# W0 loaded anew for each batch into a ring of six slots shared with mask, sum and both parts

## The chip, the cores and the metric

The kernel runs on one core of one Trainium2 chip. The metric is the device time of one launch in microseconds (us). The core's engines run side by side, each through its own instructions in order: TensorE (PE in the profile), VectorE (DVE), ScalarE (ACT), GpSimd (POOL) and SyncE (SP), which here only issues loads. They wait for each other through semaphores.

## The reference, cut to what matters

Eight batches of 256 rows go through two layers of width 1024. The first has a weight matrix of its own for each batch, made of W0, of the batch's coefficient and of its mask of zeros and ones (here all ones). The second adds a low-rank term that is chosen for each batch.

```python
def _L0_cond_ref(hidden_states, W, b, coeff, mask):
    output = jnp.einsum('bsi,oi->bso', hidden_states, W) + b
    sign = (2 * mask - 1).astype(hidden_states.dtype)
    diff = jnp.einsum('bsi,bio->bso', hidden_states, sign)
    return output + diff * coeff[:, None, None]

def _L1_cond_ref(x, adapter_mapping, W, b, lora_As, lora_Bs):
    base_out = jnp.einsum('bti,oi->bto', x, W) + b
    A = lora_As[adapter_mapping]
    Bm = lora_Bs[adapter_mapping]
    lora_h = jnp.einsum('bti,bir->btr', x, A)
    lora_out = jnp.einsum('btr,bro->bto', lora_h, Bm)
    return base_out + lora_out * 2.0

x = x + _L0_cond_ref(x, L0_cond_W, L0_cond_b, condB_coeff, mask)
x = x + _L1_cond_ref(x, itok, L1_cond_W, L1_cond_b, lora_As, lora_Bs)
```

## The kernel before

**Layer 0.** For each batch the weight is W0 + 1 on the diagonal (the residual) + coeff * (2 * mask - 1). It is made in eight units of 128 x 1024 numbers. In batch 0 a unit is one block of 128 input rows; from batch 1 on it is two blocks of rows by half of the columns: units 0 to 3 are the first half of the columns, units 4 to 7 the second (`unit`). VectorE makes the sum W0 + 2 coeff mask (`weights_sum`, L680), written over the mask in its slot of `ring`. ScalarE makes the high part in the TensorE's reduced format (`weights_high`, L499), VectorE the rest as low part (`weights_low`, L688). `step(b, k)` is `weights_sum(b, k + 1)` and then `weights_low(b, k)`. `ring`, `wc_hi` and `wc_lo` have four slots each (RING = 4). W0 lies whole in `w0_t`: it is loaded once, and GpSimd adds the diagonal once, block by block (L264).

**x and y.** x is loaded in four groups of 256 KB into `x_raw` (L216), as soon as VectorE has split the batch before it. ScalarE writes the high part of a group into `x_two` (`x_high`, L511), VectorE the low part (`x_low`, L704). TensorE multiplies high by high and low together (L347) and low by high (L353) into PSUM. The result y is added up and split in the same way: `y_copy` (ScalarE, L526), `y_sum` (VectorE, L721), `y_high` (ScalarE, L535), `y_low` (VectorE, L727), each once for the first half of the columns and once for the second.

**Layer 1.** W1 and lora_a lie side by side, also as two parts; the products stand on L385, in three column groups for each of two row blocks. The first group has 16 columns of h = y A. They are scaled and split by ScalarE and VectorE (`h_high`, L540; `h_low`, L733), turned by TensorE (`turn_h`, L420), copied (`h_copy`) and multiplied by `b_stack` (`close_group`, L429). GpSimd makes the low part of lora_a (`lora_a_low`, L274) and, over `b_stack`, that of lora_b (`lora_b_low`, L280).

**Order.** Each engine's order is written out by hand. TensorE does for each batch b: first half of layer 0 (units 0 to 3), the last group of batch b - 1 (`layer1_last`), second half of layer 0 (units 4 to 7), then `layer1(b)`: row block 0, groups 0 to 2 with the first four blocks of y, groups 0 and 1 with the last four, `turn_h(b, 0)`, the rest. VectorE and ScalarE prepare the weights and x of batch b + 1 in between. After `y_low(b, 3)` VectorE has the four `x_low(b + 1, g)` and then `h_low(b, 0)`; ScalarE after `y_high(b, 3)` the four `x_high(b + 1, g)` and then `h_high(b, 0)`. SyncE issues all loads in one order; it waits for `wc_lo_done` before a mask goes into a slot that was used.

## Time and profile before

| | us |
|---|---|
| median of three runs | 392.32 |
| lowest, highest | 391.76, 392.57 |
| the profiled execution | 392.74 |
| its span, first to last instruction | 390.9 |
| TensorE busy in it | 382.0 |
| VectorE, ScalarE, GpSimd busy | 245.9, 178.1, 49.7 |

The profiled execution's time is 1.8 us more than its span, which is what lies around the instructions. A row of the time order has start, duration, engine, line, operation, tiles out <- in, shape and count; in brackets stands the idle time of the engine before it and what ended it. Several instructions of one kind in a row are one line, whose duration runs from the first start to the last end. The matmul ends are modelled, so a busy TensorE means that it had work, not that it was at its peak.

### The profile page before, as it was taken

The numbers are of one execution on the slowest core, as the hardware profiler recorded it, in microseconds if no ns is written. First come the engines' busy times: TensorE is split into PE (matmuls) and PEld (weight loads), VectorE is DVE, ScalarE is ACT, GpSimd is POOL, SyncE is SP. The second block draws the span as 40 slices with busy tenths as digits, with TensorE's granted clock in tenths as the row PEclk, the third lists the DMA queues.
The fourth block names the chain that finished last, engine by engine and source line by source line (L and its number), as shares of the span: only waits on it lengthen the run. The fifth ranks groups of instructions, "written<-read, shape, count | busy, mean of one in ns | idle before, by whom it ended". The sixth has DMA issues, their size and how long they took to land.

```text
span 390.9 us, 5982 instructions
## 1 busy us (share of the span) xinstructions
PE 382.0 (98%) x2334; PEld 359.1 (92%) x2334; DVE 245.9 (63%) x299; ACT 178.1 (46%) x313; POOL 49.7 (13%) x44
## 2 busy tenths in 40 slices
PE   8879999999999999999999999999999999999997
PEld 8879998998989999989999899899998999998996
DVE  3978989997177932788437981579617794281200
ACT  3546946656155622556235651464515563252221
POOL 2235910020003000030000300012000300002000
DMA  8999817873544633544526436164253562001011
GB/s 288 409 397 364 305 48 223 293 219 108 195 115 161 190 81 135 162 147 157 171 60 196 150 104 216 59 215 140 65 202 111 167 186 106 6 2 54 2 54 55
DMA packets 28078, 61.76 MB, mean 158 GB/s; under 512 B 2554, under 2 KB 3730, under 8 KB 28050
## 3 DMA queue, kind: packets, MB, share of 16 engines
q1 hardware_dynamic: 25232, 52.70, 41.6%
q10 hardware_dynamic: 2754, 8.66, 5.6%
q8 instruction: 19, 0.31, 0.3%
q14 instruction: 9, 0.07, 0.1%
q0 software_dynamic: 64, 0.01, 0.0%
HBM read 52.97 MB, written 8.39 MB: 157 GB/s over the span
## 4 chain that ended last, share of the span: by engine, by line
PE 83%; DVE 6%; DMA 4%; issue 3%; ACT 2%; SPq 1%; ACTq 0%; DVEq 0%
PE z_ps L385 43%; PE y_ps L347 23%; PE y_ps L353 12%; DMA ring<-in_mask 4%; DVE ring L680 3%; PE y_ps L385 2%; PE z_ps L429 2%; DVE wc_lo L688 2%; ACT wc_hi L499 1%; PE y_ps L317 1%; PE y_ps L327 1%; DVE y_two L727 0%; PE t_ps L420 0%; DVE y_raw L721 0%; ACT z_rows L552 0%
## 5 line engine op out<-in xcount | busy, mean ns | idle before, releaser
L385 PE MATMUL z_ps<-w_hi,y_two 128*128 128x344 f32 (+1 forms) x736 | 184.0, 323 | 1.3 <-DVE y_two L727 0.7
L385 PEld LDWEIGHTS z_ps<-w_hi,y_two 128*128 128x128 f32 x736 | 129.5, 188 | 3.0 <-DVE y_two L727 1.0
L347 PE MATMUL y_ps<-x_two,wc_hi 128*128 128x512 f32 x448 | 127.5, 395 | 0.0
L688 DVE SCALAR_TENSOR_TENSOR wc_lo<-ring,coeff_neg,wc_hi 128x1024 fp32r<-128x1024 f32 (+1 forms) x67 | 92.5, 1381 | 47.3 <-ACT wc_hi L499 46.5
L385 PE MATMUL z_ps<-w_lo,y_two 128*128 128x344 f32 (+1 forms) x368 | 118.3, 321 | 0.0
L499 ACT ACTIVATE wc_hi<-ring,coeff_neg 128x1024 fp32r<-128x1024 f32 (+1 forms) x67 | 74.6, 1115 | 71.5 <-PE y_ps L353 37.3
L680 DVE SCALAR_TENSOR_TENSOR ring<-ring,coeff_two,w_t 128x1024 f32<-128x1024 int32 (+1 forms) x67 | 86.6, 1301 | 8.2 <-DMA ring<-in_mask 7.3
L347 PEld LDWEIGHTS y_ps<-x_two,wc_hi 128*128 128x128 f32 x448 | 78.1, 189 | 10.9
L353 PEld LDWEIGHTS y_ps<-x_two,wc_lo 128*128 128x128 f32 x448 | 70.9, 189 | 8.4
L353 PE MATMUL y_ps<-x_two,wc_lo 128*128 128x256 f32 x448 | 78.2, 281 | 0.0
L385 PEld LDWEIGHTS z_ps<-w_lo,y_two 128*128 128x128 f32 x368 | 69.3, 188 | 0.0
L280 POOL TENSOR_TENSOR b_stack<-b_raw,b_stack 32x1024 fp32r<-32x1024 f32 x8 | 27.5, 3435 | 119.3 <-ACT b_stack L570 119.3
L733 DVE SCALAR_TENSOR_TENSOR h_rows<-z_ps,h_rows 128x16 fp32r<-128x16 f32 x30 | 3.8, 170 | 55.2 <-ACT h_rows L540 55.2
L552 ACT ACTIVATE z_rows<-z_ps 128x344 f32<-128x344 f32 (+1 forms) x46 | 19.2, 452 | 25.3 <-PE z_ps L429 25.3
L535 ACT ACTIVATE y_two<-y_raw 128x512 fp32r<-128x512 f32 x28 | 16.9, 628 | 24.2 <-PE z_ps L429 14.9
L526 ACT ACTIVATE y_raw<-y_ps,cols_all 128x256 f32<-128x256 f32 x56 | 22.0, 473 | 10.7 <-PE y_ps L353 10.7
L721 DVE TENSOR_TENSOR y_raw<-y_ps,y_raw 128x256 f32<-128x256 f32 x56 | 19.9, 414 | 9.1 <-ACT y_raw L526 9.1
L727 DVE TENSOR_TENSOR y_two<-y_raw,y_two 128x512 fp32r<-128x512 f32 x28 | 18.5, 691 | 11.3 <-ACT y_two L535 11.0
L274 POOL TENSOR_TENSOR w_lo<-a_raw,w_hi 128x128 fp32r<-128x128 f32 x8 | 4.8, 603 | 162.5 <-ACT w_hi L565 162.5
L540 ACT ACTIVATE h_rows<-z_ps 128x16 fp32r<-128x16 f32 x30 | 3.9, 181 | 45.9 <-PE z_ps L385 45.9
L704 DVE TENSOR_TENSOR x_two<-x_raw,x_two 128x512 fp32r<-128x512 f32 x32 | 20.7, 693 | 0.1
L511 ACT ACTIVATE x_two<-x_raw 128x512 fp32r<-128x512 f32 x32 | 17.8, 620 | 5.2 <-DMA x_raw<-in_x 5.2
(49 smaller groups left out, 182.3 us busy)
## 6 DMA issues: line engine op xcount, KB each, us to landing
ring<-in_mask SPq DMA_DIRECT2D x63, 512.0 KB, 4.4
x_raw<-in_x SPq DMA_DIRECT2D x31, 256.0 KB, 6.3
out<-z_rows ACTq DMA_DIRECT2D x15, 512.0 KB, 3.2
w_raw<-in_w SPq DMA_DIRECT2D x8, 512.0 KB, 10.3
w_t<-in_w SPq DMA_DIRECT2D x7, 512.0 KB, 9.3
b_raw<-in_lora_b SPq DMA_DIRECT2D x8, 256.0 KB, 3.6
w_t<-in_w SPq DMA_DIRECT2D x2, 256.0 KB, 3.7
ring<-in_mask SPq DMA_DIRECT2D x2, 256.0 KB, 4.8
```

The lines of the kernel that those rows point to most:

```text
L280: pool.tensor_tensor(b_stack[2 * R:LR, :], b_raw[2 * R:LR, :], b_stack[2 * R:LR, :].bitcast(F32), ALU.subtract).then_inc(lora_lo_done, 1)
L347: pe.matmul(y_ps[o % HT][:, 0:2 * T], w, x_two[:, k, :, :], start=(k == 0), stop=False, skip_group_check=True)
L353: ins = pe.matmul(y_ps[o % HT][:, 0:T], w, x_two[:, k, 0, :], start=False, stop=(k == KT - 1), skip_group_check=True)
L385: ins = pe.matmul(z_bank(b, s, g)[:, 0:EDGES[g + 1] - EDGES[g]], ys[:, k, s * P:(s + 1) * P], w[:, k, EDGES[g]:EDGES[g + 1]], start=(k == ...
L499: act.activation(wc_hi[:, k % RING, lo:hi], sums[:, e % RING, lo:hi], ACT.Identity, bias=coeff_neg[:, b:b + 1]).then_inc(wc_hi_done, 1)
L526: act.activation(y_raw[:, o, :], y_ps[o % HT][:, T:2 * T], ACT.Identity, bias=b0_cols[:, o:o + 1]).then_inc(y_copied, 1)
L552: act.activation(z_rows[:, s, EDGES[g] + lo - R:EDGES[g + 1] - R], z_bank(b, s, g)[:, lo:EDGES[g + 1] - EDGES[g]], ACT.Copy).then_inc(z_do ...
L680: dve.scalar_tensor_tensor(out=to, in0=of, scalar=coeff_two[:, b:b + 1], in1=w, op0=ALU.mult, op1=ALU.add).then_inc(sum_done, 1)
L688: dve.scalar_tensor_tensor(out=wc_lo[:, k % RING, lo:hi], in0=sums[:, mask_entry(b, k) % RING, lo:hi], scalar=coeff_neg[:, b:b + 1], in1=w ...
L704: dve.tensor_tensor(x_two[:, PAIR * g:PAIR * (g + 1), 1, :], x_raw[:, PAIR * g:PAIR * (g + 1), :], x_two[:, PAIR * g:PAIR * (g + 1), 0, :] ...
L721: dve.tensor_tensor(y_raw[:, o, :], y_ps[o % HT][:, 0:T], y_raw[:, o, :], ALU.add).then_inc(y_sum_done, 1)
L727: dve.tensor_tensor(y_two[:, 1, ks, :], y_raw[:, ks, :], y_two[:, 0, ks, :].bitcast(F32), ALU.subtract).then_inc(y_lo_done, 1)
```

## The change

W0 no longer stays on chip. `ring` now has six slots of two planes: plane 0 takes W0 and then the high part in its place, plane 1 the mask, then the sum, then the low part. W0's unit is loaded for each batch beside the mask's, into a slot that TensorE has read to the end (`block_read`), and GpSimd adds the diagonal in each batch to the units 0, 1, 6 and 7, in two instructions each. x lands in the second half of `x_two`, where `x_low` then writes over it, so that x of batch b can be issued only when TensorE has ended layer 0 of batch b - 1. The orders of SyncE, GpSimd, ScalarE and VectorE are changed for it. TensorE's order and its products are the same. The core of the diff, in the order SyncE, GpSimd, ScalarE (from batch 1 on), VectorE (from batch 1 on; in batch 1 its first loop is as before):

```diff
-RING = 4
+RING = 6
-        w0_t = sb("w0_t", [P, KT, D], F32)
-        ring = sb("ring", [P, RING, D], I32)
-        sums = ring[:].bitcast(F32)
-        wc_hi = sb("wc_hi", [P, RING, D], F32R)
-        wc_lo = sb("wc_lo", [P, RING, D], F32R)
-        x_raw = sb("x_raw", [P, KT, T], F32)
+        wc_hi, wc_lo = ring[:, 0], ring[:, 1]
+        w0_at, sums, mask_at = ring_raw[:, 0], ring_raw[:, 1], ring_raw[:, 1].bitcast(I32)
+        x_raw = x_both[:, :, 1, :]
...
-            def load_mask(b, k):
-                e = mask_entry(b, k)
+            def load_weights(b, k):
+                e = entry(b, k)
                 if e >= RING:
-                    sp.wait_ge(wc_lo_done, parts(0, e - RING))
+                    block_read(sp, b, k - RING)
...
+                    sp.dma_start(slot(w0_at, e), w0_u[:, ks, cols]).then_inc(w0_in[e % RING], 16)
+                    sp.dma_start(slot(mask_at, e), mask_u[b][:, ks, cols]).then_inc(ring_in[e % RING], 16)
...
             def load_x(b, g):
-                need(sp, x_lo_done, XG * (b - 1) + g + 1)
+                if b > 0:
+                    block_read(sp, b - 1, KT - 1)
...
             for b in range(1, NB):
+                for u in range(HT):
+                    load_weights(b, u)
                 for g in range(XG):
                     load_x(b, g)
-                for k in range(RING):
-                    load_mask(b, k)
+                for u in range(HT, RING):
+                    load_weights(b, u)
                 load_lora(b)
-                for k in range(RING, KT):
-                    load_mask(b, k)
+                for u in range(RING, KT):
+                    load_weights(b, u)
...
+                    for i in range(PAIR):
+                        at = (PAIR * k + i) % HT * P
+                        blk = slot(w0_at, e)[:, i, at:at + P]
+                        ins = pool.tensor_tensor(blk, blk, ident[:], ALU.add)
+                    ins.then_inc(w0_diag, 1)
...
+            w0_diagonal(1, 0)
+            w0_diagonal(1, 1)
             lora_b_low(0)
             for b in range(1, NB):
                 lora_a_low(b)
+                w0_diagonal(b, KT - 2)
+                w0_diagonal(b, KT - 1)
                 lora_b_low(b)
+                if b + 1 < NB:
+                    pool.wait_ge(lora_lo_done, 2 * (b + 1))
+                    w0_diagonal(b + 1, 0)
+                    w0_diagonal(b + 1, 1)
...
-                for u in range(HT, KT):
+                for u in range(HT if b == 1 else RING, KT):
...
                 if b + 1 < NB:
-                    for u in range(HT - 1):
+                    for u in range(PAIR):
                         weights_high(b + 1, u)
                 for o in range(HT, KT):
                     y_copy(b, o)
                 y_high(b, 2)
                 y_high(b, 3)
                 if b + 1 < NB:
+                    weights_high(b + 1, PAIR)
                     for g in range(XG):
                         x_high(b + 1, g)
                 h_high(b, 0)
...
+                    weights_sum(b, KT - 2)
+                    weights_low(b, KT - 2)
+                    for o in range(HT):
+                        y_sum(b, o)
+                    weights_sum(b, KT - 1)
+                    weights_low(b, KT - 1)
                 y_low(b, 0)
                 y_low(b, 1)
                 if b + 1 < NB:
                     weights_sum(b + 1, 0)
-                    for u in range(HT - 1):
-                        step(b + 1, u)
+                    step(b + 1, 0)
+                    weights_low(b + 1, 1)
                 for o in range(HT, KT):
                     y_sum(b, o)
                 y_low(b, 2)
                 y_low(b, 3)
                 if b + 1 < NB:
-                    for g in range(XG):
+                    weights_sum(b + 1, PAIR)
+                    x_low(b + 1, 0)
+                    step(b + 1, PAIR)
+                    for g in range(1, XG):
                         x_low(b + 1, g)
                 h_low(b, 0)
                 if b + 1 < NB:
-                    step(b + 1, HT - 1)
+                    for u in range(HT - 1, RING - 1):
+                        step(b + 1, u)
+                    weights_low(b + 1, RING - 1)
                 h_low(b, 1)
```

## Rows read from the trace of the kernel before

**Rows 1.** The page: busy us, share of the span and instructions of each engine.
```profile
PE 382.0 (98%) x2334; PEld 359.1 (92%) x2334; DVE 245.9 (63%) x299; ACT 178.1 (46%) x313; POOL 49.7 (13%) x44
```

**Rows 2.** What TensorE waited for in the whole span: us in total, times, longest.
```profile
PE y_ps L327 <- DVE wc_lo L688: 2.0, 2, 1.3
...
PE z_ps L385 <- DVE y_two L727: 0.7, 1, 0.7
```

**Rows 3.** Stretches (the second is batch 3): busy PE, PEld, DVE, ACT, POOL, then clock, DMA share, GB/s.
```profile
9.77:19.50 9.73, 8.70 (x66) 7.89 (x65) 8.85 (x13) 5.09 (x7) 2.07 (x3) 1.00 1.03 409
197.70:244.30 46.60, 46.60 (x282) 43.68 (x281) 29.77 (x36) 21.37 (x39) 3.96 (x2) 1.00 0.47 143
```

**Rows 4.** TensorE in order of time, the batch with index 3 (start us, us).
```profile
199.98 0.63 PE L353 MATMUL y_ps<-x_two,wc_lo 128*128 128x256 f32 x4
...
223.97 0.28 PE L353 MATMUL y_ps<-x_two,wc_lo 128*128 128x256 f32 x1
...
229.98 0.33 PE L385 MATMUL z_ps<-w_lo,y_two 128*128 128x352 f32 x1
...
233.65 0.27 PE L420 MATMUL t_ps<-ident,h_rows 128*66 128x128 f32 x1
```

**Rows 5.** VectorE in order of time, the same batch.
```profile
217.56 3.25 DVE L688 SCALAR_TENSOR_TENSOR wc_lo<-ring,coeff_neg,wc_hi 128x1024 fp32r<-128x1024 f32 x1
...
223.13 1.27 DVE L680 SCALAR_TENSOR_TENSOR ring<-ring,coeff_two,w_t 128x1024 f32<-128x1024 int32 x1
...
225.52 1.40 DVE L721 TENSOR_TENSOR y_raw<-y_ps,y_raw 128x256 f32<-128x256 f32 x4
...
228.23 2.49 DVE L704 TENSOR_TENSOR x_two<-x_raw,x_two 128x512 fp32r<-128x512 f32 x4
232.26 0.26 DVE L733 SCALAR_TENSOR_TENSOR h_rows<-z_ps,h_rows 128x16 fp32r<-128x16 f32 x2 [1.53 <-ACT h_rows L540]
```

**Rows 6.** ScalarE in order of time, the same batch.
```profile
213.12 1.15 ACT L535 ACTIVATE y_two<-y_raw 128x512 fp32r<-128x512 f32 x2 [2.49 <-PE z_ps L429]
...
222.10 1.15 ACT L499 ACTIVATE wc_hi<-ring,coeff_neg 128x1024 fp32r<-128x1024 f32 x1 [2.28 <-DVE ring L680]
...
227.50 2.18 ACT L511 ACTIVATE x_two<-x_raw 128x512 fp32r<-128x512 f32 x4
```

**Rows 7.** GpSimd: the low part of lora_b in the batches 1, 3 and 7.
```profile
77.89 2.94 POOL L280 TENSOR_TENSOR b_stack<-b_raw,b_stack 32x1024 fp32r<-32x1024 f32 x1 [16.89 <-ACT b_stack L570]
...
216.23 3.49 POOL L280 TENSOR_TENSOR b_stack<-b_raw,b_stack 32x1024 fp32r<-32x1024 f32 x1 [16.99 <-ACT b_stack L570]
...
355.95 2.39 POOL L280 TENSOR_TENSOR b_stack<-b_raw,b_stack 32x1024 fp32r<-32x1024 f32 x1 [16.99 <-ACT b_stack L570]
```

**Rows 8.** GpSimd in the first 50 us: a block of W0's diagonal, W1's last three.
```profile
25.26 0.46 POOL L264 TENSOR_TENSOR w_t<-w_t,ident 128x128 f32<-128x128 f32 x1 [3.30 <-DMA w_t<-in_w]
...
39.15 3.40 POOL L269 TENSOR_TENSOR w_raw<-w_raw,ident 128x128 f32<-128x128 f32 x3 [0.38 <-DMA w_raw<-in_w]
```

**Rows 9.** Issue to landing: a mask load of batch 3, an x load, an x load at 29 to 31 us.
```profile
DMA to landing us min/median/max: 3.7/4.1/4.7
...
DMA to landing us min/median/max: 5.2/5.4/8.2
...
DMA to landing us min/median/max: 13.2/13.5/13.8
```

**Rows 10.** The end of the first batch: VectorE in order of time.
```profile
52.45 0.26 DVE L733 SCALAR_TENSOR_TENSOR h_rows<-z_ps,h_rows 128x16 fp32r<-128x16 f32 x2 [0.62 <-ACT h_rows L540]
...
55.39 1.28 DVE L688 SCALAR_TENSOR_TENSOR wc_lo<-ring,coeff_neg,wc_hi 128x1024 fp32r<-128x1024 f32 x1
...
62.01 1.27 DVE L688 SCALAR_TENSOR_TENSOR wc_lo<-ring,coeff_neg,wc_hi 128x1024 fp32r<-128x1024 f32 x1
```

**Rows 11.** The same stretch on TensorE.
```profile
54.83 0.27 PE L420 MATMUL t_ps<-ident,h_rows 128*66 128x128 f32 x1
...
57.01 0.63 PE L347 MATMUL y_ps<-x_two,wc_hi 128*128 128x512 f32 x2
```

More of the change, by code:

```diff
@@ L34, in cond_residual_two_layers @@
     HALVED = 3
-    assert PAIR * T == BANK and PAIR == 2 and ST == 2 and XG == 4 and LR == 64 and KT == 2 * RING and NB > 2
+    assert PAIR * T == BANK and PAIR == 2 and ST == 2 and XG == 4 and LR == 64 and HT < RING < KT and NB > 2
     with ExitStack() as ctx:
@@ L86, in cond_residual_two_layers @@
         x_in = [sem(f"x_in{g}") for g in range(XG)]
-        w0_in = [sem(f"w0_in{k}") for k in range(KT)]
+        w0_in = [sem(f"w0_in{j}") for j in range(RING)]
         ring_in = [sem(f"ring_in{j}") for j in range(RING)]
@@ L147, in need, with mask_landed, w0_landed @@
                 eng.wait_ge(s, n)
-        def ring_filled(eng, e):
+        def mask_landed(eng, e):
             eng.wait_ge(ring_in[e % RING], 16 * (e // RING + 1))
+        def w0_landed(eng, e):
+            eng.wait_ge(w0_in[e % RING], 16 * (e // RING + 1))
         def parts(b, k, h=1):
@@ L325, in layer0_low @@
                     ys = first_bank(o)
-                    w = wc_lo[:, k % RING, o * P:(o + 1) * P]
+                    w = wc_lo[:, entry(0, k) % RING, o * P:(o + 1) * P]
                     ins = pe.matmul(ys, w, x_two[:, k, 0, :], start=False, stop=(k == KT - 1), skip_group_check=True)
@@ L350, in unit_low @@
             def unit_low(b, u, k, o):
-                w = slot(wc_lo, u)[:, k % PAIR, (o % HT) * P:(o % HT + 1) * P]
+                w = slot(wc_lo, entry(b, u))[:, k % PAIR, (o % HT) * P:(o % HT + 1) * P]
                 ins = pe.matmul(y_ps[o % HT][:, 0:T], w, x_two[:, k, 0, :], start=False, stop=(k == KT - 1),
@@ L646, in _ @@
                 store(b, 0)
+                if b + 1 < NB:
+                    for u in range(HT, RING):
+                        weights_high(b + 1, u)
                 h_high(b, 1)
@@ L669, in weights_sum @@
                 else:
-                    ring_filled(dve, e)
-                if h == 1:
-                    dve.wait_ge(w0_in[k], 16)
-                elif b == 0:
-                    dve.wait_ge(w0_diag, k + 1)
-                if b == 0:
-                    to, of, w = sums[:, e % RING, lo:hi], ring[:, e % RING, lo:hi], w0_t[:, k, lo:hi]
-                else:
-                    to, of, w = slot(sums, e), slot(ring, e), w0_t[:, unit(k)[0], unit(k)[1]]
-                dve.scalar_tensor_tensor(out=to, in0=of, scalar=coeff_two[:, b:b + 1], in1=w,
+                    mask_landed(dve, e)
+                if h == 1 or not has_diagonal(b, k):
+                    w0_landed(dve, e)
+                else:
+                    dve.wait_ge(w0_diag, diagonals(b, k))
+                dve.scalar_tensor_tensor(out=sums[:, e % RING, lo:hi], in0=mask_at[:, e % RING, lo:hi],
+                                         scalar=coeff_two[:, b:b + 1], in1=w0_at[:, e % RING, lo:hi],
                                          op0=ALU.mult, op1=ALU.add).then_inc(sum_done, 1)
@@ L687, in weights_low @@
                 dve.wait_ge(sum_done, n)
-                dve.scalar_tensor_tensor(out=wc_lo[:, k % RING, lo:hi], in0=sums[:, mask_entry(b, k) % RING, lo:hi],
-                                         scalar=coeff_neg[:, b:b + 1], in1=wc_hi[:, k % RING, lo:hi].bitcast(F32),
+                e = entry(b, k)
+                dve.scalar_tensor_tensor(out=wc_lo[:, e % RING, lo:hi], in0=sums[:, e % RING, lo:hi],
+                                         scalar=coeff_neg[:, b:b + 1], in1=wc_hi[:, e % RING, lo:hi].bitcast(F32),
                                          op0=ALU.add, op1=ALU.subtract).then_inc(wc_lo_done, 1)
@@ L784, in _ @@
             for b in range(1, NB):
-                for u in range(HT, KT):
-                    if u == (HT + 1 if b == 1 else KT - 1):
-                        for o in range(HT):
-                            y_sum(b, o)
-                    step(b, u)
+                if b == 1:
+                    for u in range(HT, KT):
+                        if u == HT + 1:
+                            for o in range(HT):
+                                y_sum(b, o)
+                        step(b, u)
+                else:
+                    weights_sum(b, KT - 2)
+                    weights_low(b, KT - 2)
+                    for o in range(HT):
+                        y_sum(b, o)
+                    weights_sum(b, KT - 1)
+                    weights_low(b, KT - 1)
                 y_low(b, 0)
```

63 lines of the change are left out of this document (37 added, 26 removed).

## The prediction

> **What bounds the kernel now.** I read first the page's busy times [rows 1], then what TensorE waited for [rows 2], then the table of stretches [rows 3], and at last the time order of one batch on each engine [rows 4 to 7]. The page shows TensorE busy in 382.0 of 390.9 us. The view of waits shows that nearly all of its waiting lies before 37 us; after that only 0.7 us stand, in batch 1, behind `y_low`. [...] So from batch 1 on the kernel is a chain of matmuls without a gap. The change doesn't touch the products, so it can win only in the first 37 us, and it loses every microsecond by which a helper engine comes later than TensorE asks. The work below is therefore a search for what now comes last in front of a TensorE wait. I take batch 3 as the pattern: layer 0 begins at 197.7, ends at 224.2, `turn_h(3, 0)` is reached at 233.65 [rows 3, 4].
>
> **Parts that cost nothing in batches 2 to 7.** W0's extra 4.2 MB for each batch: the stretch moved 143 GB/s, and 4.2 MB in 46.6 us are 90 GB/s more, against 409 GB/s that the DMA did in a full stretch [rows 3]. The slots: the first unit of batch 3 is read at 200.6 [rows 4], its loads for unit 6 are issued at about 200.7 and 201.1, and a mask lands 4.7 us after its issue at the latest [rows 9], 205.8. TensorE wants that unit at 218.5. x in the place of `x_two`: x of batch 4 can be issued when layer 0 has ended, from 224.3, the fourth group at 225.7 after four issues of about 0.47 us; by 5.4 us from issue to landing it is there at 231, by 8.2 us at 233.9 [rows 9]. That is in time for ScalarE as computed below. The pieces of x are half as long; from the rows I can give no price, I take 0 and at most the 1.3 us of the rival below.
>
> **GpSimd's diagonal.** Four instructions of 0.46 us [rows 8] come before `weights_sum(4, 0)` and `(4, 1)`, and they stand behind `lora_b_low(3)`. Step by step, in batch 3's clock: the sum of unit 6 starts at 205.9, high part 207.2 to 208.3, low part to 209.6, `y_copy` from 208.3, the four `y_sum` to 211.0, the sum of unit 7 to 212.2, its high part to 213.4. ScalarE's `y_high` thus starts at 213.4 instead of 213.12 [rows 6]. Before, `lora_b_low` started 3.11 us behind it, at 216.23 [rows 6, 7]; now 216.5. It took 3.49 us beside VectorE and 2.39 us in batch 7, where VectorE was idle [rows 7]; a low part of VectorE that started at 217.56 took 3.25 us and ended 1.1 us after it [rows 5]: the two engines hold each other up. VectorE is idle here after the change (`y_low(3, 1)` ends at 215.9 and the next sum waits for the diagonal), so I take 2.39: 218.9. Two blocks: 219.8. The third block starts at once and ends at 220.25, and only then `weights_sum(4, 0)` runs, to 221.5; the fourth block to 221.95.
>
> **VectorE's order.** A sum or a low part follows the one before it after 1.20 us (223.13 to 225.52 for two), the four `y_sum` and two `y_low` take 2.71 us (225.52 to 228.23), four `x_low` 2.49, spacing 0.61 [rows 5]; a high part on ScalarE takes 1.15, four `x_high` 2.18, spacing 0.54 [rows 6]. From 222.0: sum (4, 1) to 223.2, low (4, 0) to 224.4, low (4, 1) to 225.7 (its high part runs 223.3 to 224.4). So `y_sum` begins at 225.7 where it began at 225.52: the later start is paid for by one sum and one low part that moved behind. `y_low(3, 2)` is there at 227.8, TensorE wants it at 229.8 [rows 4], no wait. VectorE is through with it at 228.4.
>
> Now what moved behind. Before, the four `x_low` and then `h_low(3, 0)` followed; `h_low` ended at 232.52, 1.1 us before TensorE reached `turn_h` at 233.65, and it had itself waited 1.53 us for h [rows 4, 5]. After the change: sum (4, 2) 228.4 to 229.65; high part on ScalarE 229.75 to 230.85, and only behind it `x_high(4, 0)`, to 231.45 (x has landed); VectorE idle for 1.85 us, then `x_low(4, 0)` 231.5 to 232.1, sum (4, 3) to 233.3, low (4, 2) to 234.5, three `x_low` to 236.35, `h_low(3, 0)` to 236.6. TensorE waits in order at `turn_h`, until 236.7. That is 3.05 us in each of the batches 2 to 6, five of them: 15.3 us. Batch 7 prepares nothing and has no such wait. What is late next: `h_low(3, 1)` comes behind sum (4, 4), low (4, 3), sum (4, 5), low (4, 4) and (4, 5), some 1 us before the second `turn_h`, if that is 3.05 us later too; nothing more.
>
> The ends: if GpSimd's blocks don't stop VectorE and the sums start when the second block is done, `y_sum` starts 0.9 earlier, and ScalarE's 0.3 fall away: 1.9 us a batch. If `lora_b_low` takes its 3.49 us all the same, 4.15.
>
> **Batch 1.** Its first part is as before. `lora_b_low(1)` started 20.9 us after layer 0 of the batch (77.89 against 57.01) [rows 7, 11], against 18.8 in the pattern (216.5 against 197.7). So everything there is 2.0 us later: 5.05 us, of which the 0.7 us in front of `y_low` was already waited [rows 2]: 4.4 us, from 3.4 to 5.8.
>
> **The start.** In batch 0 the loads stand in the same order as before, at 409 GB/s and DMA share 1.03 [rows 3]. That x loads issued at 29 to 31 us landed 13.5 us later [rows 9] shows a queue that is long; earlier issues of the last two units don't bring them in sooner. I take 0, at best 2 us for the two waits on `wc_lo` of 2.0 us in rows 2. But behind W1, whose last block was there at about 41.7 us [rows 8], now come eight loads of 512 KB for batch 1 and then x: 4.19 MB at 409 GB/s to 52.0, x 1.05 MB to 54.5. ScalarE has the four `x_high(1, g)` ahead of `h_high(0, 0)`: to 55.2, `h_high` and `h_low` to 55.7. TensorE was at `turn_h(0, 0)` at 54.83 [rows 11], `h_low` was done at 52.71 [rows 10]: 0.9 us. Then ScalarE's high part of unit 0 ends at 56.9; VectorE has `x_low(1, 1)` and sum (1, 1) to 57.7 and low (1, 0) from 57.7 to 59.0, where it was at 55.39 [rows 10]; TensorE wants it 0.5 us after the start of the batch, at 58.4: 0.6 us. VectorE then works without a gap and is 2.3 us later than before, which costs some 0.4 us more at unit 2. Together 1.9 us, from 0.3 (a third of a load's time sooner) to 3.5.
>
> [...]
>
> **The sum.** 15.3 + 4.4 + 1.9 = 21.6 us on the profiled execution's 392.74 (span 390.9 and 1.8 around it), 414.3; it lies 0.4 over the median of 392.32, so 413.9. With all low ends 9.5 + 3.4 + 0.3 - 2.0 = 11.2, 403.5; with all high ends 20.8 + 5.8 + 3.5 = 30.1, 422.4.
>
> **Rivals.** *TensorE's clock falls in the new waits.* All rows show 1.00, and the longest wait among them is 1.3 us [rows 2, 3]; the waits here are 3 to 5 us, so the rows neither show nor exclude it. [...]
>
> *x comes too late.* x of the next batch is now issued only at the end of layer 0. It holds `h_low` up only if the fourth group lands after 235.2, 9.5 us after its issue; 8.2 was the longest in the pattern [rows 9]. At twice the median, 10.8 us, it costs 1.3 us in each of six batches, 8 us: 422.
>
> *VectorE is in time, and the kernel is faster.* The place is `turn_h`; the point is that `h_low` ends by 233.6, 3.05 us sooner than worked out. Then the six waits are gone, the 0.7 us of batch 1 too (its sum no longer sits behind GpSimd in front of `y_sum`), and the two waits of the start of 2.0 us: with half of that kept, 392.3 - 0.7 - 1.0 = 390.6. Against it: six instructions and a round trip to ScalarE stand in the order of VectorE ahead of `h_low`, 8.2 us between `y_low` and `h_low`, and none is optional. Only if the waits exactly cancel is it within 0.2%.
>
> **How the numbers follow.** A measurement of this kernel tells about 0.2% (0.8 us) from no change. Forecast (wait at `turn_h`) 0.80; clock 0.07; x late 0.07; in time and faster 0.04; in time, no difference 0.02. Likeliest: 413.9. Range: the forecast's own ends weighed a little inwards at the bottom, since not all low ends come together, and outwards at the top for the two slow rivals, 405 to 423. Faster 0.04, same 0.02, slower 0.94.
>
> **What would show it.** In the changed kernel's waits of TensorE: the first line is L420's successor (the transpose of h) <- VectorE's h_rows, six times, 3 us in five and 5 in one, and about 1 us in batch 0. In VectorE's time order of a batch: one idle place in front of `x_low(b + 1, 0)`, released by ScalarE's x_two, of about 1.8 us, and one in front of `weights_sum(b + 1, 0)`, released by GpSimd's diagonal, of about 4 us. The stretch of a batch is 49.6 us with TensorE 46.6 busy. The prediction is wrong if `y_low(b, 2)` or a weight's unit holds TensorE instead, if batch 2 to 6 take 46.6 us, if the granted clock shows less than 1.00 after a wait, or if the first batch ends sooner than 57.0 us.

## The result, and the profile after

| | before | after |
|---|---|---|
| median of the runs, us | 392.2 | 426.13 |
| lowest, highest | 391.76, 392.57 | 425.54, 429.74 |
| ratio, 95% interval | | 1.0885, 1.0824 to 1.0946 |
| profiled execution, its span | 392.74, 390.9 | 429.74, 427.7 |

The change costs 33.9 us, where 21.7 were forecast. The sign, the place and, from batch 2 on, the size of the waits were right; the time lies above the range, which ended at 423. The profiled execution is the slowest of the four, 3.6 us over the median, so its parts add up to 36.8 us of span.

One word on the names of the batches. Batch 0 begins at 7.7 us before the change, batch 1 at 57.0, batch 2 at 104.5, batch 3 at 151.1 and batch 4 at 197.7. So what the rows, and the prediction with them, call batch 3 is batch 4 by this count. The batches 2 to 6 are alike to 0.01 us there, so no number of the forecast hangs on it. Below, the batches have their own numbers.

The page after has TensorE 13.9 us busier with the same 2334 matmuls, and a row that goes with it: its granted clock, in tenths, is below full in nine of the forty slices (the busy time before is in rows 1).

```profile
span 427.7 us, 6068 instructions
...
PE 395.9 (93%) x2334; PEld 372.6 (87%) x2334; DVE 234.1 (55%) x299; ACT 176.4 (41%) x313; POOL 74.2 (17%) x100
...
PEclk9899979998899989999899998999989999899999
```

The waits of TensorE after, in total, times, longest, against [rows 2]: 23.0 us at L459, which is the transpose in `turn_h`, in seven waits, and 2.6 at the first product.

```profile
PE t_ps L459 <- issue: 19.6, 6, 4.0
PE t_ps L459 <- DVE h_rows L771: 3.4, 1, 3.4
PE y_ps L356 <- DVE x_two L742: 2.6, 1, 2.6
...
PE y_ps L366 <- DVE ring L726: 1.2, 2, 0.8
PE z_ps L424 <- DVE y_two L751: 0.6, 1, 0.6
```

The stretches after, against [rows 3]. The columns are the stretch, then busy us (xinstructions) of each engine, granted clock, DMA share and GB/s. From `turn_h` of batch 3 to that of batch 4 (208.5 to 259.8) it is 51.3 us, where a batch took 46.6. The last two rows are the 4 us behind the wait of batch 3 (which ends at 208.48) and the 4 us after that: 16 matmuls at clock 0.57 and 27 at clock 1.00.

```profile
core 0: us, PE busy (x) PEld busy (x) DVE busy (x) ACT busy (x) POOL busy (x), PEclk, DMA share, GB/s
10.54:37.78 27.24, 25.49 (x192) 24.86 (x193) 24.60 (x27) 13.70 (x18) 8.91 (x11) 0.94 1.03 366
37.78:61.00 23.22, 19.82 (x120) 19.41 (x121) 15.22 (x22) 13.54 (x24) 13.04 (x14) 0.95 1.05 373
157.10:208.50 51.40, 48.25 (x281) 45.16 (x282) 27.93 (x37) 20.99 (x38) 7.30 (x10) 0.97 0.64 205
208.50:259.80 51.30, 48.18 (x281) 45.06 (x282) 27.98 (x37) 21.00 (x38) 7.31 (x10) 0.97 0.67 216
208.48:212.48 4.00, 4.00 (x16) 4.00 (x17) 3.13 (x3) 1.07 (x3) 0.00 (x0) 0.57 0.41 107
212.48:216.48 4.00, 4.00 (x27) 4.00 (x26) 2.18 (x3) 2.65 (x3) 0.00 (x0) 1.00 0.32 131
```

VectorE in batch 4 after, against [rows 5] (the batch begins at 220.54; the forecast's times, made for 197.66, are 22.9 us earlier).

```profile
243.37 1.40 DVE L716 SCALAR_TENSOR_TENSOR ring_raw<-ring_raw,coeff_two 128x1024 f32<-128x1024 int32 x1 [3.94 <-POOL ring_raw L289]
245.19 1.28 DVE L716 SCALAR_TENSOR_TENSOR ring_raw<-ring_raw,coeff_two 128x1024 f32<-128x1024 int32 x1 [0.42 <-POOL ring_raw L289]
246.39 2.59 DVE L726 SCALAR_TENSOR_TENSOR ring<-ring_raw,coeff_neg,ring 128x1024 fp32r<-128x1024 f32 x2
248.90 1.41 DVE L759 TENSOR_TENSOR y_raw<-y_ps,y_raw 128x256 f32<-128x256 f32 x4
250.34 1.36 DVE L765 TENSOR_TENSOR y_two<-y_raw,y_two 128x512 fp32r<-128x512 f32 x2
251.62 1.28 DVE L716 SCALAR_TENSOR_TENSOR ring_raw<-ring_raw,coeff_two 128x1024 f32<-128x1024 int32 x1
254.63 0.69 DVE L742 TENSOR_TENSOR x_two<-x_both,x_two 128x512 fp32r<-128x512 f32 x1 [1.74 <-ACT x_two L547]
255.24 1.28 DVE L716 SCALAR_TENSOR_TENSOR ring_raw<-ring_raw,coeff_two 128x1024 f32<-128x1024 int32 x1
256.44 1.27 DVE L726 SCALAR_TENSOR_TENSOR ring<-ring_raw,coeff_neg,ring 128x1024 fp32r<-128x1024 f32 x1
257.63 1.89 DVE L742 TENSOR_TENSOR x_two<-x_both,x_two 128x512 fp32r<-128x512 f32 x3
259.44 0.24 DVE L771 SCALAR_TENSOR_TENSOR h_rows<-z_ps,h_rows 128x16 fp32r<-128x16 f32 x2
```

TensorE at the `turn_h` of that batch:

```profile
259.79 0.27 PE L459 MATMUL t_ps<-ident,h_rows 128*66 128x128 f32 x1 [3.12 <-issue]
```

The forecast, moved by 22.9 us, has the sum of unit 0 at 243.2 (measured 243.37), `y_sum` at 248.6 (248.90), the sum of unit 2 at 251.3 (251.62), the first `x_low` at 254.4 (254.63), `h_low` done at 259.5 (259.68), `turn_h` at 259.6 (259.79). The idle time of 1.74 us in front of `x_low`, released by ScalarE, is there too.

| stretch | more than before, us: forecast | profile of after | profile of a_again |
|---|---|---|---|
| until layer 0 of batch 1 begins (57.0 before) | 1.9 | 6.2 | 2.9 |
| batch 1 (47.5 before) | 4.4 | 6.7 | 5.6 |
| batches 2 to 6 (46.57 each before) | 15.3 | 23.8 | 22.7 |

The waits of the batches 2 to 6 were 3.55, 3.14, 3.12, 3.04 and 2.73 us, 15.6 together, forecast 15.3. That leaves 8.2 us of the 23.8, between 1.62 and 1.66 in each batch; run filler below shows that they go with the clock. In a_again the waits are 3.19, 2.98, 3.22, 2.71 and 2.71 us, 14.8 together, and 7.9 are left, 1.5 to 1.7 in a batch.

### The profile page after: what moved, and what is told of

It reads as the page before. It is cut to its first block, busy times and chain, and to the rows that moved or that the text cites. A ratio compares the mean times of both kernels' runs of the same rounds, so it can differ in the third digit from the quotient of the medians.

```text
span 427.7 us, 6068 instructions
## 1 busy us (share of the span) xinstructions
PE 395.9 (93%) x2334; PEld 372.6 (87%) x2334; DVE 234.1 (55%) x299; ACT 176.4 (41%) x313; POOL 74.2 (17%) x100
## 4 chain that ended last, share of the span: by engine, by line
PE 67%; issue 10%; DMA 7%; SPq 6%; DVE 4%; POOL 3%; ACT 3%; POOLq 0%; DVEq 0%
PE z_ps L424 34%; PE y_ps L386 19%; PE y_ps L392 10%; DMA ring_raw<-in_w 5%; DMA x_both<-in_x 2%; PE z_ps L468 2%; SPq L221 2%; POOL ring_raw L289 2%; DVE ring_raw L716 2%; DVE ring L726 1%; SPq L230 1%; SPq L222 1%; POOL b_stack L311 1%; ACT x_two L547 1%; ACT ring L537 1%
## 5 line engine op out<-in xcount | busy, mean ns | idle before, releaser
L716 DVE SCALAR_TENSOR_TENSOR ring_raw<-ring_raw,coeff_two 128x1024 f32<-128x1024 int32 (+1 forms) x67 | 83.3, 1244 | 106.6 <-DMA ring_raw<-in_mask 80.0
L537 ACT ACTIVATE ring<-ring_raw,coeff_neg 128x1024 fp32r<-128x1024 f32 (+1 forms) x67 | 73.9, 1112 | 134.3 <-DVE ring_raw L716 131.8
L386 PE MATMUL y_ps<-x_two,ring 128*128 128x512 f32 x448 | 128.2, 396 | 0.0
L726 DVE SCALAR_TENSOR_TENSOR ring<-ring_raw,coeff_neg,ring 128x1024 fp32r<-128x1024 f32 (+1 forms) x67 | 83.1, 1249 | 29.9 <-ACT ring L537 29.6
L386 PEld LDWEIGHTS y_ps<-x_two,ring 128*128 128x128 f32 x448 | 78.6, 190 | 10.7
L392 PEld LDWEIGHTS y_ps<-x_two,ring 128*128 128x128 f32 x448 | 71.3, 190 | 8.6
L392 PE MATMUL y_ps<-x_two,ring 128*128 128x256 f32 x448 | 78.5, 282 | 0.0
L289 POOL TENSOR_TENSOR ring_raw<-ring_raw,ident 128x128 f32<-128x128 f32 x56 | 34.3, 637 | 53.4 <-DMA ring_raw<-in_w 52.9
L742 DVE TENSOR_TENSOR x_two<-x_both,x_two 128x512 fp32r<-128x512 f32 x32 | 21.5, 701 | 21.4 <-ACT x_two L547 21.4
L311 POOL TENSOR_TENSOR b_stack<-b_raw,b_stack 32x1024 fp32r<-32x1024 f32 x8 | 19.1, 2391 | 58.6 <-ACT b_stack L606 58.5
L459 PE MATMUL t_ps<-ident,h_rows 128*66 128x128 f32 x16 | 4.7, 297 | 23.0 <-issue 19.6
L547 ACT ACTIVATE x_two<-x_both 128x512 fp32r<-128x512 f32 x32 | 18.1, 619 | 17.3 <-DMA x_both<-in_x 16.9
L562 ACT ACTIVATE y_raw<-y_ps,cols_all 128x256 f32<-128x256 f32 x56 | 21.7, 468 | 6.1 <-PE y_ps L392 6.1
L459 PEld LDWEIGHTS t_ps<-ident,h_rows 128*66 128x66 f32 x16 | 1.9, 116 | 24.8 <-issue 24.7
L356 PE MATMUL y_ps<-x_two,ring 128*128 128x256 f32 x112 | 17.4, 299 | 2.6 <-DVE x_two L742 2.6
```

Of the source, the lines that this page charges most:

```text
L289: ins = pool.tensor_tensor(blk, blk, ident[:], ALU.add)
L311: pool.tensor_tensor(b_stack[2 * R:LR, :], b_raw[2 * R:LR, :], b_stack[2 * R:LR, :].bitcast(F32), ALU.subtract).then_inc(lora_lo_done, 1)
L386: pe.matmul(y_ps[o % HT][:, 0:2 * T], w, x_two[:, k, :, :], start=(k == 0), stop=False, skip_group_check=True)
L392: ins = pe.matmul(y_ps[o % HT][:, 0:T], w, x_two[:, k, 0, :], start=False, stop=(k == KT - 1), skip_group_check=True)
L537: act.activation(wc_hi[:, e % RING, lo:hi], sums[:, e % RING, lo:hi], ACT.Identity, bias=coeff_neg[:, b:b + 1]).then_inc(wc_hi_done, 1)
L547: act.activation(x_two[:, PAIR * g:PAIR * (g + 1), 0, :], x_raw[:, PAIR * g:PAIR * (g + 1), :], ACT.Copy).then_inc(x_hi_done, 1)
```

## The experiments

All medians below are in us. The changed kernel beside the first group took 424.29 (run a_again). The kernel before was between 392.13 and 392.28 in all groups.

**a_again, the changed kernel once more.**

> The changed kernel as it is, for a second profile and as the yardstick of the runs beside it. Theory: each of the batches 2 to 6 takes 51.3 us (46.6 of products, 3.1 of waiting at turn_h, 1.6 from TensorE's lower clock behind the wait), to within 0.2 us. The start (layer 0 of batch 1 began at 63.2 us in the first profile, 57.0 before the change) is the part that may move: the profiled execution was 3.6 us over the median of the runs. If the start varies, it begins between 59 and 63 here. Time 426 us. Rival: the batches themselves vary and the start does not.

Measured: 424.29, ratio 1.0819 (1.0790 to 1.0848). The batches 2 to 6 took 51.26, 51.15, 51.28, 50.95 and 50.91 us, and layer 0 of batch 1 began at 59.9 instead of 63.2. So the batches 2 to 6 repeat within 0.5 us. The start varies by 3.3 us, and batch 1, at 53.1 and 54.3 us, by 1.1. The time came 1.7 us under the 426 expected.

**filler: the wait and the clock apart.**

```diff
+                if s == 0 and 0 < b < NB - 1:
+                    pe.wait_ge(h_stacked, ST * b)
+                    warm_up(18 if b == 1 else 14)
                 pe.wait_ge(h_hi_done, 2 * (ST * b + s + 1))
```

> TensorE gets 14 transposes of the identity (18 in batch 1) into the free bank ahead of turn_h(b, 0), 0.21 us each, which fit into the wait; nothing else changes. Theory (wait and clock are two costs): turn_h comes at the same time, the granted clock stays 1.00 behind it, a batch takes 49.7 us instead of 51.3, in all 10 us less, 416. Rival (the wait alone carries the loss, and the lower clock is covered by something later): the same time as the changed kernel, 426.

Measured: 416.56, ratio 1.0623 (1.0605 to 1.0641), 7.7 us less than a_again; the batches 2 to 6 took 49.4 to 50.0. TensorE in order of time, and the stretch of 4 us behind the same wait:

```profile
198.56 1.69 PE L345 MATMUL t_ps<-ident 128*128 128x128 f32 x14
201.63 0.27 PE L462 MATMUL t_ps<-ident,h_rows 128*66 128x128 f32 x1 [1.38 <-issue]
```

```profile
201.63:205.63 4.00, 4.00 (x26) 4.00 (x27) 2.50 (x3) 1.98 (x5) 0.00 (x0) 1.00 0.45 99
```

The 14 transposes took 1.69 us and not the 3 that I had reckoned, so 1.38 us of waiting were left in batch 3, which these rows show; `turn_h` came no sooner. The clock stayed at 1.00 in the batches 2 to 6. So the time in which TensorE cannot go on is as long as before, and the batches 2 to 6 are still 1.35 us shorter on the mean than in a_again: the lower clock is a cost of its own. In batch 1, with 2.64 us of waiting left, the clock fell to 0.69.

**half: a part of the work behind `h_low`.**

```diff
                     step(b + 1, PAIR)
+                h_low(b, 0)
+                if b + 1 < NB:
                     for g in range(1, XG):
                         x_low(b + 1, g)
-                h_low(b, 0)
-                if b + 1 < NB:
                     for u in range(HT - 1, RING - 1):
```

> One edit: VectorE does h_low(b, 0) ahead of x_low(b + 1, 1 to 3) instead of behind them, 1.8 us sooner. Theory: the wait at turn_h falls from 3.1 to 1.3 us, and the clock stays at 1.00 behind so short a wait, so a batch takes 47.9 us and the whole 426 - 5 x 3.4 - 3 = 406 us. Rival (the clock falls behind every wait of this kind): 1.8 us a batch, 415. Rival (h_low is not what TensorE waits for): no change, 426.

Measured: 408.08, ratio 1.0433 (1.0385 to 1.0481), 16.2 us less than a_again. The waits at `turn_h` of the batches 2 to 6 were 0.93, 1.15, 0.94, 0.92 and 0.86, the clock behind each 1.00, the batches 47.5 to 48.5. Three `x_low` of 0.6 us ahead of `h_low` cost 3.1 us a batch against a_again, 2.0 of it as waiting at this place and some 1.5 through the clock, less what the second wait below takes back. Not expected: a second wait of 0.2 to 0.5 us at `turn_h(b, 1)` in three batches.

**nodiag: without GpSimd's diagonal in front of the sums.** The kernel leaves out the diagonal of the units 0 and 1 from batch 2 on, so its output is not the reference's; the two helper functions that count the diagonals follow suit and are not shown.

```diff
                 if b + 1 < NB:
-                    pool.wait_ge(lora_lo_done, 2 * (b + 1))
-                    w0_diagonal(b + 1, 0)
-                    w0_diagonal(b + 1, 1)
+                    pass
```

> Left out: the diagonal of W0 in the units 0 and 1 of the batches 2 to 7 (GpSimd's four blocks behind lora_b_low), and the waits on it; the output is not the reference's there. Theory: weights_sum(b + 1, 0) starts right behind y_low(b, 1), but y_sum(b, 4) can't start before layer 0 has ended and its copies are made, so h_low comes only 1.0 to 1.7 us sooner: wait 1.4 to 2.1 us, a batch 48.0 to 50.3 us depending on whether the clock falls, 410 to 419 in all. Rival (GpSimd's diagonal is the cause of the whole wait): no wait, 46.6 us a batch, 397. Rival (it is none of the cause): 426.

Measured: 407.36, ratio 1.0387 (1.0359 to 1.0414), waits of 0.94 in each of the batches 2 to 6, a batch 47.6 to 48.2. VectorE in batch 3, which begins at 159.97:

```profile
186.03 1.52 DVE L757 TENSOR_TENSOR y_raw<-y_ps,y_raw 128x256 f32<-128x256 f32 x4
...
196.69 0.25 DVE L769 SCALAR_TENSOR_TENSOR h_rows<-z_ps,h_rows 128x16 fp32r<-128x16 f32 x2
```

`y_sum` begins 26.1 us after the batch, in the changed kernel 28.4. The diagonal behind `lora_b_low` makes 2.2 of the 3.1 us of waiting, more than the 1.0 to 1.7 expected, because `y_sum` can begin with the first bank, before layer 0 has ended: it begins at 186.03, and the last product of layer 0 ends at 186.53. Neither the order nor the diagonal is the whole cause. half and nodiag each take some 2 us off the same wait of some 3, so together more than all of it. VectorE had slack of 1.1 us before [rows 4, 5], and both draw on it.

**order: h taken out from behind the weights.**

```diff
                     weights_high(b + 1, PAIR)
-                    for g in range(XG):
-                        x_high(b + 1, g)
+                    x_high(b + 1, 0)
+                    x_high(b + 1, 1)
                 h_high(b, 0)
+                if b + 1 < NB:
+                    x_high(b + 1, 2)
+                    x_high(b + 1, 3)
+                h_copy(b, 0)
...
                     weights_sum(b + 1, PAIR)
+                    weights_sum(b + 1, PAIR + 1)
                     x_low(b + 1, 0)
-                    step(b + 1, PAIR)
+                h_low(b, 0)
...
```

The rest moves to match: the high part of unit 3 behind `h_copy(b, 0)`, the remaining low parts behind `h_low(b, 0)`, and `h_low(b, 1)` ahead of the last low part.

> The orders around h changed, the loads and the ring as in the changed kernel: VectorE does sum (b + 1, 2), sum (b + 1, 3), x_low 0, h_low(b, 0), then low (b + 1, 2), x_low 1 to 3 and the rest, with h_low(b, 1) ahead of the last low part; ScalarE does h_high(b, 0) after two of the four x_high and h_copy ahead of the high part of unit 3. Theory (the order of VectorE is the whole loss from batch 1 on): no wait at turn_h, 46.6 us a batch, clock 1.00, so W0's loads and GpSimd's diagonal cost nothing there; what is left is the start: 426 - 5 x 4.8 - 5 = 397 us, between 395 and 401. Rival (the loads or the diagonal hold something up as well): a new wait in front of a weight's unit or of y_low and over 48 us a batch, 405 or more.

Measured: 400.78, ratio 1.0201 (1.0167 to 1.0234). The wait at the first `turn_h` is gone from batch 1 on, and the clock is 1.00 in the batches 2 to 6. But the second `turn_h` waits 0.85 to 1.5 us in five batches, a hold-up of the rival's kind, though at another place and a smaller price. VectorE and ScalarE in batch 4 (begins at 206.39):

```profile
244.54 1.28 DVE L719 SCALAR_TENSOR_TENSOR ring_raw<-ring_raw,coeff_two 128x1024 f32<-128x1024 int32 x1 [0.34 <-DMA ring_raw<-in_mask]
...
248.88 1.28 DVE L719 SCALAR_TENSOR_TENSOR ring_raw<-ring_raw,coeff_two 128x1024 f32<-128x1024 int32 x1 [1.86 <-DMA ring_raw<-in_mask]
```

```profile
250.20 1.15 ACT L537 ACTIVATE ring<-ring_raw,coeff_neg 128x1024 fp32r<-128x1024 f32 x1 [3.15 <-DVE ring_raw L719]
251.25 0.24 ACT L576 ACTIVATE h_rows<-z_ps 128x16 fp32r<-128x16 f32 x2
```

The mask of unit 5, issued at 237.2 behind x and three other loads, is there at 248.9, 11.6 us later; the high part of unit 5 then holds up `h_high(4, 1)`. So the sentence of the theory that W0's loads cost nothing was wrong for this order: x and two units go out in one burst, 3.1 MB. At `turn_h(0, 0)` TensorE still waits 1.75 us, and the clock behind it is down into the first 4 us of batch 1 (0.50 over 60.94 to 64.94).

**order_w4 and order_hearly: two ways round the burst.** Both start from run order. In order_hearly VectorE also does `h_low(b, 1)` ahead of the sum of unit 5, which is not shown.

```diff
+                load_weights(b, HT)
                 for g in range(XG):
                     load_x(b, g)
-                for u in range(HT, RING):
+                for u in range(HT + 1, RING):
```

> Run order with one edit in SyncE's order: the loads of unit 4 of the next batch go ahead of the four x loads instead of behind them (its slot is free 2.8 us before layer 0 ends). In run order the second turn_h waited 0.85 to 1.5 us in a batch for ScalarE's h_high(b, 1), which stood behind the high part of unit 5, whose mask landed 11.6 us after its issue, behind x and three other loads. Theory (the burst of x and two units is the next late thing): unit 5 lands some 2 us sooner, the second wait goes, a batch takes 46.6 to 46.9 us; 5 us off run order's 400.8, 396. Rival (ScalarE's own order, not the landing): the wait stays near 1 us, 400.

```diff
                 if b + 1 < NB:
-                    for u in range(HT, RING):
-                        weights_high(b + 1, u)
+                    weights_high(b + 1, HT)
                 h_high(b, 1)
                 h_copy(b, 1)
+                if b + 1 < NB:
+                    weights_high(b + 1, HT + 1)
```

> Run order with the loads as they were, but with h of the second row block taken out of their way: ScalarE does h_high(b, 1) and h_copy(b, 1) ahead of the high part of unit 5, VectorE h_low(b, 1) ahead of the sum of unit 5. Theory: the late landing then hits nothing that TensorE asks for soon; no wait at either turn_h, 46.6 us a batch, 396. Rival (the DMA is full enough that another unit comes late): a wait in front of a unit, 398 or more.

Measured: order_w4 400.03 (ratio 1.0189, 1.0169 to 1.0210), order_hearly 396.52 (1.0121, 1.0088 to 1.0155). In both the batches 2 to 6 take 46.52 to 46.55 us with no wait of TensorE, so each removes the second wait, and the landing was its cause. order_w4 gains nothing in all: its edit also puts another megabyte ahead of x(1) at the start, and the wait at `turn_h(0, 0)` grows from 1.75 to 6.97 us. At 384 GB/s, the rate of after over 37 to 57 us, that megabyte is some 2.7 us, an estimate; where the other 2.5 come from is open. TensorE there:

```profile
62.06 0.39 PE L460 MATMUL t_ps<-ident,h_rows 128*66 128x128 f32 x1 [6.97 <-DVE h_rows L775]
```

**loads: x(1) ahead of two units.**

```diff
-                for u in range(HT):
+                early = PAIR if b == 1 else HT
+                for u in range(early):
                     load_weights(b, u)
                 for g in range(XG):
                     load_x(b, g)
-                for u in range(HT, RING):
+                for u in range(early, RING):
```

> One edit in SyncE's order, for batch 1 only: x(1) is loaded behind the units 0 and 1 of batch 1 instead of behind the units 0 to 3, that is with 2.1 MB less ahead of it. Theory (the wait at turn_h(0, 0) comes from x(1) landing behind W1 and four units, since ScalarE has x_high(1, g) ahead of h_high(0, 0)): x lands 5 us sooner, the 3.4 us wait goes, and with it the lower clock behind it (1.4 us); 2 to 5 us off the time, 421 to 424. Rival (x lands late because its pieces in x_two are half as long): the wait stays, 426.

Measured: 423.45, ratio 1.0814 (1.0786 to 1.0842): 0.8 us less than a_again, within the two intervals. The wait at `turn_h(0, 0)` went and layer 0 of batch 1 began at 57.4, but batch 1 then took 55.7 us instead of 53.1. ScalarE:

```profile
48.55 2.85 ACT L548 ACTIVATE x_two<-x_both 128x512 fp32r<-128x512 f32 x4 [2.26 <-DMA x_both<-in_x]
...
62.62 0.31 ACT L602 ACTIVATE w_hi<-a_raw 128x128 fp32r<-128x128 f32 x1 [2.80 <-DMA a_raw<-in_lora_a]
```

x(1) is split from 48.6 us (54.0 in a_again). What was won is given back in batch 1, 2.6 us in all. Of that 1.4 stand ahead of `turn_h(1, 0)`: lora_a lands only at 62.6 and holds ScalarE for 2.8 us, and TensorE then waits 0.96 us for ScalarE's high part of a unit. The other 1.2 stand behind the same wait of 4.61 us, where the clock is 0.50 over 4 us instead of 0.59.

**xown: x in a buffer of its own.**

```diff
-        x_raw = x_both[:, :, 1, :]
+        x_raw = sb("x_raw", [P, KT, T], F32)
...
             def load_x(b, g):
-                if b > 0:
-                    block_read(sp, b - 1, KT - 1)
+                need(sp, x_lo_done, XG * (b - 1) + g + 1)
...
             def x_high(b, g):
                 act.wait_ge(x_in[g], 16 * (b + 1))
+                if b > 0:
+                    block_read(act, b - 1, PAIR * g + PAIR - 1 if b == 1 else KT - 1)
```

> x lands in a buffer of its own in one piece for each partition and is issued when VectorE has split the batch before it, both as before the change; ring, W0 and all orders stay changed. Theory (where x lands is no cost in batches 2 to 7, VectorE's order is): 51.3 us a batch, wait at turn_h 3.1 us, as in the changed kernel. At the start x(0, 0) lands at 5.8 us as before instead of 9.1, and the first products come at 7.7 instead of 10.5 us; the first stage ends some 1 us sooner. Time 424 to 426. Rival (landing x in x_two is a cost of its own in each batch): 48 to 50 us a batch, 415.

Measured: 421.38, ratio 1.0745 (1.0729 to 1.0760), 2.9 us less than a_again and 2.6 under the lower end of what was expected. The batches 2 to 5 took 50.8 to 51.4 us, as in a_again; batch 6 took 49.6, since the clock did not fall behind its wait (1.00 over the 4 us behind 2.88 us of waiting). Where x lands is thus no cost in these batches, but it is one at the start: the first stage (until the first product of layer 1) ended at 35.5 us, in after at 37.8, in a_again at 37.6, before the change at 36.6. ScalarE's first split:

```profile
5.79 0.63 ACT L548 ACTIVATE x_two<-x_raw 128x512 fp32r<-128x512 f32 x1 [2.63 <-DMA x_raw<-in_x]
```

**both: order and loads together.** The two diffs above.

> The orders of run order and the loads of run loads together. Theory: the batches 46.6 us, clock 1.00, and a start that costs 0 to 3 us against the kernel before the change: 392 to 396 us. Rival: the start keeps 4 us or more through DMA traffic that is the price of loading W0 beside the mask: 397 or more.

Measured: 398.59 as the median of five launches, ratio 1.0178 (1.0144 to 1.0212), not different from order alone; a sixth launch took 756.27 us and is not in these numbers. The rival's bound of 397 is passed, but not at the start that it named. Layer 0 of batch 1 began at 57.5, 0.5 us later than before the change. Batch 1 took 50.8 us, 3.3 more, with a wait of 2.61 us for ScalarE's high part of a unit. The batches 2 to 6 took 3.9 us more together, among them a wait of 2.60 us at the second `turn_h` of batch 6, the place where run order waits.

**final and final2: towards a kernel that loads W0 eight times and loses nothing.** final is order_hearly and xown with this edit:

```diff
             for b in range(1, NB):
-                for u in range(HT):
-                    load_weights(b, u)
                 for g in range(XG):
                     load_x(b, g)
-                for u in range(HT, RING):
+                for u in range(RING):
                     load_weights(b, u)
```

> Run order_hearly with x in a buffer of its own as before the change (run xown) and the four x loads of the next batch ahead of its units, so that they go out half a batch sooner. Theory: nothing waits from batch 1 on (46.6 us a batch, clock 1.00), x(1) lands by 46 us as before the change, so turn_h(0, 0) doesn't wait, and layer 0 of batch 1 begins at 57 to 58 us; 392 to 394 us, within 0.5% of the kernel before. Rival (W0's second 4.2 MB for batch 1 keeps the DMA full until 55 us and starves the first units of batch 1): batch 1 takes 49 us or more, 395 to 397.

Measured: 393.52, ratio 1.0037 (1.0021 to 1.0053). Layer 0 of batch 1 began at 56.7 (57.0 before). Batch 1 took 49.0 us, the rival's number, while the time is the theory's. ScalarE there:

```profile
61.80 0.31 ACT L600 ACTIVATE w_hi<-a_raw 128x128 fp32r<-128x128 f32 x1 [2.67 <-DMA a_raw<-in_lora_a]
62.02 2.18 ACT L534 ACTIVATE ring<-ring_raw,coeff_neg 128x1024 fp32r<-128x1024 f32 x2
```

final2 has `lora_a_high(1)` behind `weights_high(1, 3)` instead of ahead of `weights_high(1, 2)`:

> Run final with one edit: in ScalarE's order the high part of lora_a for batch 1 goes behind the high parts of the units 2 and 3 instead of ahead of them. In run final lora_a of batch 1 landed only at 61.8 us, behind six units, and ScalarE waited 2.67 us for it with the high part of unit 2 behind it; TensorE waited 0.85 us there and its second half began 1.35 us late. Theory: that wait goes, batch 1 takes 47.5 us as before the change instead of 49.0, and the time is 392.1 us, between 391.6 and 392.6: no difference from the kernel before, so loading W0 eight times costs nothing once the orders fit. Rival (the first units of batch 1 land too late anyway): 393.5 as run final.

Measured: 391.71, ratio 0.9993 (0.9984 to 1.0002): no difference from the kernel before. Layer 0 of batch 1 began at 56.0 and batch 1 took 47.1 us. The page and TensorE's waits of final2:

```profile
PE 381.4 (98%) x2334; PEld 358.4 (92%) x2334; DVE 234.6 (60%) x299; ACT 174.8 (45%) x313; POOL 77.3 (20%) x100
...
PEclk9999999999999999999999999999999999999999
...
PE y_ps L363 <- DVE ring L729: 1.0, 2, 0.7
...
PE t_ps L456 <- ACT h_rows L575: 0.4, 1, 0.4
```

## Why the prediction was right and wrong

**What bounds it, and where the loss would be: right.** TensorE had no slack from batch 1 on. Of its waits before the change, 5.9 us in all, 5.2 end by 36.61 us; behind that its view of waits has only the 0.72 us of batch 1, and in the stretch of [rows 3] it was busy all of the 46.60 us, at clock 1.00.

```profile
36.61 0.40 PE L385 MATMUL z_ps<-w_hi,y_two 128*128 128x352 f32 x1 [0.59 <-DVE y_two L713]
...
90.01 0.43 PE L385 MATMUL z_ps<-w_hi,y_two 128*128 128x352 f32 x1 [0.72 <-DVE y_two L727]
```

Every microsecond came from waits of TensorE or from its clock: of the 36.8 us of span, 22.9 are more idle time and 13.9 more busy time with the same products. final2 moves the same W0 bytes with the same ring and GpSimd work in 391.7 us, so the loads, the slots and the diagonal are not a cost in themselves; their place in the orders is. The forecast's sentence that they cost nothing held in the changed kernel and not in run order, where the mask of unit 5 took 11.6 us to land and not the 4.7 of the rows. final2 keeps x in its own buffer, so it says nothing for x in the place of `x_two`, which costs at the start.

**VectorE's order and GpSimd's diagonal: right.** Each step came within 0.3 us, the wait of a batch 3.05 against 3.12 measured (2.96 in a_again). half, nodiag and order each shorten the wait by taking a part out of the chain. `lora_b_low` took the 2.39 us that the forecast chose between two values (2.38 to 2.40 in the eight batches of after).

**The clock: the step that failed.** I gave it a chance of 0.07 as a rival, on the ground that no row showed a lower clock, though the longest wait among them was 1.3 us and the forecast's own waits were 3 to 5. It came true beside the forecast and not in its place, and with it one of the signs of being wrong that the prediction names, a clock under 1.00 after a wait. The runs showed 8.2 us for it in the batches 2 to 6 of after and 7.9 in a_again, and run filler got most of that back. No row of before gives a price for it; the upper end of the range, moved outwards for this rival too, rested there on my own estimate. In after the loss was 1.62 to 1.66 us behind waits of 2.73 as of 3.55 us, so it does not go by the length of the wait. In batch 1, too, the part behind `turn_h` took 2.5 us more than before behind a wait of 3.98 (after), and 1.5 more behind one of 4.61 (a_again). With what after showed for it the sum would have been 15.3 + 8.2 for the batches 2 to 6 and 4.4 + 2.5 for batch 1, with 1.9 for the start 32.3, 424.6. In after the 4 us behind the seven waits at `turn_h` show 0.50 to 0.58, against 1.00 in the batches 2 to 6 of filler; other runs have exceptions, listed in the last section.

**The start: the term that was mis-sized.** Forecast 1.9, 6.2 and 2.9 in the two profiles. ScalarE's rows of after, with TensorE's:

```profile
9.13 0.63 ACT L547 ACTIVATE x_two<-x_both 128x512 fp32r<-128x512 f32 x1 [5.79 <-DMA x_both<-in_x]
...
56.12 2.87 ACT L547 ACTIVATE x_two<-x_both 128x512 fp32r<-128x512 f32 x4 [8.81 <-DMA x_both<-in_x]
```

```profile
10.54 0.50 PE L356 MATMUL y_ps<-x_two,ring 128*128 128x256 f32 x2 [2.59 <-DVE x_two L742]
...
59.57 0.40 PE L459 MATMUL t_ps<-ident,h_rows 128*66 128x128 f32 x1 [3.40 <-DVE h_rows L771]
```

Three things were missing. First, x(0, 0) is split at 9.13 us instead of 5.76, and the first products begin at 10.5 instead of 7.7. In the ten profiles in which x lands in the halves of `x_two` it came between 6.38 and 9.13; in the four with a buffer of its own (before, xown, final, final2) between 5.68 and 5.88. "I take 0" for the shorter pieces was wrong at this one place, where x shares the DMA with the first units (DMA share 1.03 over 5 to 9 us in after): x(0, 0) took 7.9 us from issue to landing in after, and 4.5 before the change and in xown. The first stage ended at 36.5 to 38.7 us in the ten, and at 35.5 to 36.3 in xown, final and final2. These three lie under the 36.6 of before: with x in its old place the change wins up to 1.1 us of the "at best 2" (in final2 the waits for a unit's low part are 1.0 us instead of 2.0), and in after the late x costs more than that.

Second, x(1) came at 56.1, forecast 52.6. Of these 3.5 us, 2.8 are W1: its last block landed at 44.5 instead of 41.7. The other 0.7 are the rate, 384 GB/s from 37 to 57 us and not 409. Shorter pieces are not shown to be the cause of that: before the change the DMA moved 384 GB/s over 20 to 30 us too. `turn_h(0, 0)` waited 3.40 us, forecast 0.9. Third, the clock fell behind both waits (0.57 and 0.50).

In a_again x(0, 0) was as late (9.01) and the first stage 0.2 us shorter, but W1's last block landed at 42.3 and x(1) at 54.0, `turn_h(0, 0)` waited 1.48 us and the clock stayed at 1.00 behind it. So nearly all of the 3.3 us between the two starts lies behind the first stage. Over 30 to 40 us the DMA moved 306 GB/s in after and 351 in a_again; why is open.

**Batch 1: its wait was somewhat over-sized, its clock left out.** The wait was 3.98 us in after and 4.61 in a_again, forecast 5.05, net 4.4. In after the lower clock behind `turn_h(0, 0)` reaches into the batch (0.50 over its first 2.4 us) and makes TensorE itself later there, which shortens the wait. With the clock behind the wait as well the batch cost 6.7, in a_again 5.6.

**The terms together.** In after 15.2 us were missing from the sum: 8.2 for the clock in the batches 2 to 6, 4.3 at the start, 2.3 in batch 1 (the clock, less a shorter wait) and 0.3 of waiting. In a_again 9.6 were missing: 7.9, 1.0 and 1.2 in the same order, with 0.5 less of waiting. The clock is the larger part in both.

**x too late: no.** From x(2) on ScalarE had no idle time ahead of the four groups or between them, in both profiles (254.0 to 256.2 us in batch 4). Only x(1) came late, at the start. **In time and faster: no**, and run final2 shows what being in time takes: another order, and x in its old buffer.

## What to carry to other kernels

When one engine runs without a gap, write down for each of its waits when the helper engines get there, and count what an edit puts ahead of that point in their order, not how busy they are: here VectorE was idle for 45% of the time and still 3 us late. Put a term for the lower clock beside every new wait of TensorE of some 2.5 us or more (here it was also down behind three shorter ones, of 1.75, 1.78 and 2.33), also where the trace of before shows no lower clock, because its waits may simply have been too short: here 1.5 to 1.7 us behind the waits of 2.7 to 3.6 us, up to 2.5 in batch 1, and nothing behind some of nearly the same length. A load that moves needs its place in the one queue looked at: what goes out in the same burst, and which engine holds other work behind its landing.
